# A fused attention and mixture-of-experts layer on eight cores: half 0 of x in one load and one group of the norm, its first keys in two pairs, and the FFN's first turn in two banks

## The chip, the cores and the metric

The kernel runs on the 8 cores of one Trainium2 chip, each with its own program copy and data: four sequences of 1024 tokens, two cores to a sequence, 512 tokens to a core. A core loads its whole sequence (it needs all keys and values), its own half first. Nothing is exchanged between cores. The metric is device time in microseconds, that of the slowest core.

## The reference

One layer in float32, C = 256, 16 heads of 16 channels:

```python
x = x + attn(layernorm(x))                # no mask, linear attention
x = x + ffn(layernorm(x))

# attn
q, k, v = y @ Wq.T + bq, y @ Wk.T + bk, y @ Wv.T + bv      # y = layernorm(x)
q = softmax(q, over the 16 channels of a head)
k = softmax(k, over the tokens)
state = einsum('bhnd,bhne->bhde', k, v)
out = einsum('bhnd,bhde->bhne', q, state)
out = layernorm(out) * ln_g + ln_b
return out @ Wo.T + bo

# ffn: 16 experts of 128, a router (sigmoid scores, 2 of 4 groups, 4 experts), a shared part of 512
out = sum_e combine[:, e] * relu(y @ up_e.T)**2 @ down_e.T + relu(y @ shared_up.T)**2 @ shared_down.T
```

## The kernel before, in words

The program is written out by hand, engine by engine: each engine has its own list of instructions in order, and semaphores order them against each other. Names: the 1024 tokens are two halves of 512 (half 0 is the core's own), a half is four tiles of 128 tokens. Products are made exact enough by splitting each operand into a high and a low part of a reduced float32 (w_hi and w_lo, xT_hi and xT_lo, f_hi and f_lo), so every product is three passes: high by high, low weight by high, high weight by low. The high part is a copy by ScalarE, the low part a subtraction, by GpSimd for weights and by VectorE for activations.

- Loads. SyncE (SP) issues nearly all: x_tok in four loads of 256 KB (two tiles each, semaphores x_in[0] to x_in[3]; lines 243 to 247, with the key weights raw_k in between), then the other weights. The 64 KB identity, which the transposes need, is issued by ScalarE (line 748).
- The norm of x. VectorE takes statistics (`x_stats`, line 874), means and variances (`ln_var`, 836), ScalarE a logarithm and an exponential for the root (`ln_root`, 636 and 638), VectorE refines it in a few dependent small operations (`ln_norm`, 856 to 863) and applies it (`apply`, 867, into xn); ScalarE applies tiles 1 and 7 (661). A table, LN_GROUPS, says which tiles go together: before, x0 (tiles 0, 1), x1 (2, 3), x2 (4 to 7).
- TensorE first runs matmuls of ones with no use of the result (`warm`, 298), then transposes xn (`x_turn`, 305). One bank of PSUM takes one channel half of all four tiles. ScalarE copies it to xT_hi (667), VectorE makes xT_lo (881). Then the keys (`key`, `key_pass`, 315), the queries (`query`, 344), and the same for half 1.
- Attention proper follows: softmax of the keys, x by e, state, output, projection, residual, with small products on TensorE all the way.
- The FFN begins with f_turn (458): the normed x1 is transposed in two turns of two tiles, each into one bank (FT_BANK), then f_high on ScalarE (700) and f_low on VectorE (981). The first four of 20 chunks of hidden channels (EARLY) are computed half by half (`up_by_half`, 509), so that half 0 can start while half 1 is still in its norm; `gate` (471) makes the router's logits. From there up and down products (509, 544) alternate to the end.

The order around the places that the change touches, in TensorE's list:

```python
f_turn(0)
warm(2, WARM_BANK)
up_by_half(0, range(1))
gate(0)
up_by_half(0, range(1, EARLY))
f_turn(1)
```

GpSimd (`pool`) begins with the low parts of the key and query weights, then o_bias (1177) and bv_heads (1181), which attention needs later, then the low parts of the FFN's weights (1159).

Of the kernel before, what the change touches and what calls it, by code (L numbers as in the profile page):

```python
# [14 lines left out]
F32 = mybir.dt.float32  # L15
# [15 lines left out]
LN_GROUPS = {"x0": (0, 2), "x1": (2, 4), "x2": (4, 8), "o0": (8, 10), "f0": (12, 14), "o1": (10, 12), "f1": (14, 16)}  # L31
# [17 lines left out]
def layer_kernel(nc, x, weights, rows, columns, identity, masks, out):  # L49
# [16 lines left out]
    with ExitStack() as ctx:  # L66
# [91 lines left out]
        FT_BANK = (4, 2)  # L158
# [135 lines left out]
        def _(pe):  # L294
# [4 lines left out]

            def x_turn(h):  # L300
# [8 lines left out]
            def key_pass(h, c, w, a):  # L309

                for k in range(KC):
                    pe.wait_ge(xT_lo_done if a is xT_lo else xT_hi_done, h * KC + k + 1)
                    at = K_W + k * C + c * P
                    first, last = w is w_hi and a is xT_hi and k == 0, a is xT_lo and k == KC - 1
                    mm = pe.matmul(bank[:, K_BANK[h][c], :], w[:, at:at + P], a[:, k, h * TOK:(h + 1) * TOK],  # L315
# [4 lines left out]
            def key(h):  # L320
                pe.wait_ge(k_w_hi, 1)
                if h == 0:

                    for c in range(KC):
                        key_pass(h, c, w_hi, xT_hi)
                    pe.wait_ge(k_w_lo, 1)
                    for c in range(KC):
                        key_pass(h, c, w_lo, xT_hi)
                    for c in range(KC):
                        key_pass(h, c, w_hi, xT_lo)  # L330
                else:
                    for c in range(KC):
                        key_pass(h, c, w_hi, xT_hi)
                        key_pass(h, c, w_lo, xT_hi)
                        key_pass(h, c, w_hi, xT_lo)
# [178 lines left out]
            def up_by_half(h, chunks):  # L514

                pe.wait_ge(fT_hi, h + 1)
# [44 lines left out]
            warm(16, 7)  # L561
            pe.wait_ge(var_ready, LN_ORDER["x0"] + 1)
            warm(3, 7)
# [692 lines left out]
```

## Time and profile before

| | |
|---|---|
| Median of 3 runs | 109.06 us (108.58 to 109.28) |
| The profiled execution's own time | 109.07 us |
| Its span on the slowest core (7) | 107.3 us |
| Spans of the eight cores | 106.2 to 107.3 us |
| Share of TensorE, VectorE, ScalarE, GpSimd in the span | 95%, 73%, 49%, 34% |

The time lies 1.77 us above the span: it has in it what comes ahead of the first and behind the last instruction. Matmuls are pipelined in the trace, so TensorE's 95% is not 95% of its peak; where it stands still is seen from its weight loads (PEld) and from the idle time in brackets behind a row, with the engine and line that ended it.

### The profile page before, as it was taken

To read this page: it belongs to the slowest core of one execution; us is meant where nothing else is said; L and a number is where in the kernel's file an instruction comes from. 1 tells how busy PE (TensorE), PEld (TensorE's weight loads), DVE (VectorE), ACT (ScalarE), POOL (GpSimd) and SP (SyncE) were. 2 spreads that over 40 slices of the span, in tenths; PEclk is the share of its full clock that TensorE was granted. 3 is DMA by queue.
4 is the path that set the end of the run, shared out by engine and by line. 5 is a ranking of instruction groups with operands and counts; after the bars stand their busy time and mean duration, and the time that the engine had idled before them with its cause. 6 is when DMAs were issued, how large, how long until landed. Compare 5 with 4: busy or idle time off the path is not lost.

```text
span 107.3 us, 1746 instructions; the slowest of 8 cores (106.2 to 107.3 us)
## 1 busy us (share of the span) xinstructions
PE 101.7 (95%) x598; PEld 88.4 (82%) x598; DVE 78.1 (73%) x204; ACT 52.1 (49%) x114; POOL 36.7 (34%) x35
## 2 busy tenths in 40 slices
PE   6988899999999999999999999999999999999990
PEld 6985589879999899797988888888888888888880
DVE  0279999897946788962489165996999997777481
ACT  4034728669745347645692864463646532222200
POOL 0001490459696400019200074564477530000000
PEclk9999999999999999999999999999999999999999
DMA  2989999200600700002740038899953600000005
GB/s 62 213 190 287 374 270 309 76 0 0 177 21 0 186 15 0 0 0 47 199 137 14 12 77 187 200 272 270 257 212 116 275 0 0 0 6 0 0 0 196
DMA packets 4360, 12.50 MB, mean 116 GB/s; under 512 B 624, under 2 KB 1136, under 8 KB 3968
## 3 DMA queue, kind: packets, MB, share of 16 engines
q1 hardware_dynamic: 4208, 12.33, 40.7%
q8 instruction: 5, 0.08, 0.3%
q10 hardware_dynamic: 144, 0.07, 0.2%
q14 instruction: 3, 0.02, 0.1%
HBM read 11.83 MB, written 0.56 MB: 115 GB/s over the span
## 4 chain that ended last, share of the span: by engine, by line
PE 86%; DMA 5%; DVE 3%; ACT 2%; issue 1%; SPq 0%; DVEq 0%
PE bank L509 27%; PE bank L544 23%; PE bank L387 7%; PE bank L315 6%; DMA x_tok<-x 5%; PE bank L446 3%; PE bank L344 3%; PE bank L555 3%; PE bank L298 2%; PE bank L434 2%; PE bank L471 1%; PE bank L305 1%; PE bank L379 1%; ACT f_hi L700 1%; PE bank L400 1%; PE bank L426 1%
## 5 line engine op out<-in xcount | busy, mean ns | idle before, releaser
L1159 POOL TENSOR_TENSOR w_lo<-raw_f,w_hi 128x512 fp32r<-128x512 f32 x20 | 25.7, 1295 | 35.5 <-ACT w_hi L689 22.7
L720 ACT ACTIVATE xT_hi<-bank 128x512 fp32r<-128x512 f32 x20 | 12.0, 600 | 21.7 <-DVE bank L1055 21.6
L1062 DVE TENSOR_TENSOR xT_lo<-bank,xT_hi 128x512 fp32r<-128x512 f32 x20 | 13.6, 682 | 3.4 <-ACT xT_hi L720 3.3
L509 PE MATMUL bank<-f_hi,w_hi 128*128 128x512 f32 (+1 forms) x48 | 13.5, 364 | 0.5 <-ACT f_hi L700 0.5
L509 PE MATMUL bank<-f_lo,w_hi 128*128 128x512 f32 (+1 forms) x48 | 13.3, 358 | 0.0
L509 PE MATMUL bank<-f_hi,w_lo 128*128 128x512 f32 (+1 forms) x48 | 13.1, 353 | 0.0
L689 ACT ACTIVATE w_hi<-raw_f 128x512 fp32r<-128x512 f32 x20 | 12.2, 625 | 0.0
L298 PE MATMUL bank<-ones_c 128*128 128x128 f32 x70 | 10.5, 311 | 1.3 <-DVE eps_c L1066 1.1
L1055 DVE SCALAR_TENSOR_TENSOR bank<-bank,e_chan 128x512 f32<-128x512 f32 x16 | 11.2, 699 | 0.5
L298 PEld LDWEIGHTS bank<-ones_c 128*128 128x128 f32 x70 | 9.9, 224 | 1.5 <-DVE eps_c L1066 1.1
L544 PE MATMUL bank<-xT_lo,w_hi 128*128 128x512 f32 x36 | 11.1, 389 | 0.0
L544 PE MATMUL bank<-xT_hi,w_lo 128*128 128x512 f32 x36 | 11.1, 389 | 0.0
L544 PE MATMUL bank<-xT_hi,w_hi 128*128 128x512 f32 x36 | 11.1, 389 | 0.0
L509 PEld LDWEIGHTS bank<-f_hi,w_hi 128*128 128x128 f32 x48 | 8.3, 189 | 2.0 <-ACT f_hi L700 0.9
L509 PEld LDWEIGHTS bank<-f_lo,w_hi 128*128 128x128 f32 x48 | 8.5, 188 | 1.7 <-DVE f_lo L981 0.4
L509 PEld LDWEIGHTS bank<-f_hi,w_lo 128*128 128x128 f32 x48 | 8.5, 188 | 1.3
L1051 DVE SCALAR_TENSOR_TENSOR e_chan<-bank,e_tok 128x512 f32<-128x512 f32 x8 | 5.5, 687 | 3.8 <-PE bank L509 3.8
L387 PE MATMUL bank<-e_tok,xn 128*128 128x128 f32 x64 | 7.7, 277 | 0.2 <-ACT e_tok L678 0.2
L544 PEld LDWEIGHTS bank<-xT_lo,w_hi 128*128 128x128 f32 x36 | 6.8, 188 | 1.4
L544 PEld LDWEIGHTS bank<-xT_hi,w_hi 128*128 128x128 f32 x36 | 6.8, 188 | 1.4
L544 PEld LDWEIGHTS bank<-xT_hi,w_lo 128*128 128x128 f32 x36 | 6.8, 188 | 1.4
L387 PEld LDWEIGHTS bank<-e_tok,xn 128*128 128x128 f32 x64 | 7.4, 192 | 0.5 <-ACT e_tok L678 0.5
(156 smaller groups left out, 174.3 us busy)
## 6 DMA issues: line engine op xcount, KB each, us to landing
raw_f<-weights SPq DMA_DIRECT2D x10, 512.0 KB, 8.3
e_tok<-g_dram SPq DMA_DIRECT2D x2, 1024.0 KB, 6.5
x_tok<-x SPq DMA_DIRECT2D x4, 256.0 KB, 6.1
xn<-g_dram SPq DMA_DIRECT2D x1, 1024.0 KB, 9.8
xn<-g_dram SPq DMA_DIRECT2D x1, 512.0 KB, 7.0
row_c<-rows SPq DMA_DIRECT2D x1, 392.0 KB, 7.7
raw_k<-weights SPq DMA_DIRECT2D x1, 256.0 KB, 6.8
raw_q<-weights SPq DMA_DIRECT2D x1, 256.0 KB, 7.8
```

Source lines behind the costliest of these rows:

```text
L298: pe.matmul(bank[:, at, 0:P], ones_c[:], ones_c[:], start=True, stop=True)
L315: mm = pe.matmul(bank[:, K_BANK[h][c], :], w[:, at:at + P], a[:, k, h * TOK:(h + 1) * TOK], start=first, stop=last)
L344: mm = pe.matmul(dst, a[:, k, t * P:(t + 1) * P], w[:, w_at + k * C:w_at + (k + 1) * C], start=first and n == 0, stop=n == 3 * KC - 1, ski ...
L387: mm = pe.matmul(bank[:, XE_BANK[c][k], c * P:(c + 1) * P], xn[:, t, k * P:(k + 1) * P], e_tok[:, t, c * P:(c + 1) * P], start=t == 0, sto ...
L509: mm = pe.matmul(bank[:, HID_BANKS[j % len(HID_BANKS)], tokens], w[:, at:at + P], a[:, k, tokens], start=n == 0, stop=n == 3 * KC - 1)
L544: mm = pe.matmul(bank[:, DOWN_BANKS[c], :], w[:, col:col + P], part[:, j % HB, :], start=j == 0 and n == 0, stop=j == CH - LATE - 1 and n ...
L689: a.activation(w_hi[:, f_columns(j)], f_raw(j), ACT.Copy).then_inc(f_w_hi, 1)
L720: a.activation(y_hi[:, j % HB, :], y, ACT.Copy).then_inc(y_hi_done, 1)
L1051: v.scalar_tensor_tensor(out=u[:, j % HB, :], in0=hid, scalar=0.0, in1=g_of(e), op0=ALU.max, op1=ALU.mult).then_inc(weighed, 1)
L1055: v.scalar_tensor_tensor(out=bank[:, Y_BANKS[j % YR], :], in0=hid, scalar=0.0, in1=u[:, j % HB, :], op0=ALU.max, op1=ALU.mult).then_inc(ro ...
L1062: v.tensor_tensor(y_lo[:, j % HB, :], bank[:, Y_BANKS[j % YR], :], y_hi[:, j % HB, :].bitcast(F32), ALU.subtract).then_inc(y_lo_done, 1)
L1159: g.tensor_tensor(w_lo[:, f_columns(j)], f_raw(j), w_hi[:, f_columns(j)].bitcast(F32), ALU.subtract).then_inc(f_w_lo, 1)
```

## The change

- LN_GROUPS: x0 and x1 become one group of four tiles, x0 = (0, 4). Half 0 of x comes in one load of 512 KB (a row of 4 KB for each partition instead of two of 2 KB). `ln_norm` of a group wider than two uses two wide operations with a wait between, where it had one small operation for each tile.
- The identity is issued by SP behind the load of x, and no longer by ScalarE.
- The transposes of half 0 go pair by pair of tiles, both channel halves of a pair in one bank; ScalarE and VectorE copy and subtract a pair at a time; the first keys are matmuls of 256 tokens, pair by pair within each of the three passes.
- ScalarE casts the query weights ahead of the root of half 1 and not behind it. GpSimd waits for six applied tiles ahead of o_bias.
- Warm matmuls: 14, then a wait for x, 4, a wait for the variances, 5 (it was 16, 3, 5); one fewer ahead of the first turn of the FFN.
- FFN: turn 0 writes its two channel halves into two banks (4 and 3), and each is copied when it is there; the first chunk waits for each part. Turn 1 stands one chunk earlier in TensorE's list.

The core of the diff:

```diff
-LN_GROUPS = {"x0": (0, 2), "x1": (2, 4), "x2": (4, 8), "o0": (8, 10), "f0": (12, 14), "o1": (10, 12), "f1": (14, 16)}
+LN_GROUPS = {"x0": (0, 4), "x2": (4, 8), "o0": (8, 10), "f0": (12, 14), "o1": (10, 12), "f1": (14, 16)}
-        FT_BANK = (4, 2)
+        FT_BANK = ((4, 3), (2, 2))
-            sp.dma_start(x_tok[:, 0:2, :], own[:, 0:2, :]).then_inc(x_in[0], 16)
-            sp.dma_start(x_tok[:, 2:4, :], own[:, 2:4, :]).then_inc(x_in[1], 16)
+            sp.dma_start(x_tok[:, 0:OWN, :], own).then_inc(x_in[0], 16)
+            sp.dma_start(ident_c[:], identity).then_inc(ident_in, 16)
             sp.dma_start(raw_k[:], weights[:, 0:PIECE]).then_inc(k_in, 16)
...
+            def x_turn_pair(j):
+
+                for c in range(KC):
+                    for t in (2 * j, 2 * j + 1):
+                        if c == 0:
+                            pe.wait_ge(*xn_ready(t))
+                        mm = pe.transpose(bank[:, XT_BANK[0][j], c * 2 * P + (t % 2) * P:c * 2 * P + (t % 2 + 1) * P],
+                                          xn[:, t, c * P:(c + 1) * P], ident)
+                mm.then_inc(xT_full, 1)
...
+            def key_pair(j, w, a):
+
+                pe.wait_ge(xT_lo_done if a is xT_lo else xT_hi_done, j + 1)
+                tokens = slice(j * 2 * P, (j + 1) * 2 * P)
+                for c in range(KC):
+                    for k in range(KC):
+                        at = K_W + k * C + c * P
+                        mm = pe.matmul(bank[:, K_BANK[0][c], tokens], w[:, at:at + P], a[:, k, tokens],
+                                       start=j == 0 and w is w_hi and a is xT_hi and k == 0,
+                                       stop=j == 1 and a is xT_lo and k == KC - 1, skip_group_check=True)
+                    if j == 1 and a is xT_lo:
+                        mm.then_inc(k_full, 1)
...
-                        mm = pe.transpose(bank[:, FT_BANK[j], c * 2 * P + (t % 2) * P:c * 2 * P + (t % 2 + 1) * P],
-                                          fn[:, t, c * P:(c + 1) * P], ident)
-                mm.then_inc(fT_full, 1)
+                        at = c * 2 * P * j + (t % 2) * P
+                        mm = pe.transpose(bank[:, FT_BANK[j][c], at:at + P], fn[:, t, c * P:(c + 1) * P], ident)
+                    if j == 0 or c == KC - 1:
+                        mm.then_inc(fT_full, 1)
...
+                        if n < KC and lo_ready == 1:
+                            pe.wait_ge(fT_hi, k + 1)
...
-            warm(16, 7)
+            warm(14, 7)
+            pe.wait_ge(x_in[0], 16)
+            warm(4, 7)
             pe.wait_ge(var_ready, LN_ORDER["x0"] + 1)
-            warm(3, 7)
-            pe.wait_ge(var_ready, LN_ORDER["x1"] + 1)
             warm(5, 7)
             pe.wait_ge(ident_in, 16)
-            x_turn(0)
-            key(0)
+            x_turn_pair(0)
+            x_turn_pair(1)
+            pe.wait_ge(k_w_hi, 1)
+            for j in range(2):
+                key_pair(j, w_hi, xT_hi)
+            pe.wait_ge(k_w_lo, 1)
+            for j in range(2):
+                key_pair(j, w_lo, xT_hi)
+            for j in range(2):
+                key_pair(j, w_hi, xT_lo)
             query(0)
...
-            warm(4, WARM_BANK)
+            warm(3, WARM_BANK)
             f_turn(0)
             warm(2, WARM_BANK)
             up_by_half(0, range(1))
             gate(0)
-            up_by_half(0, range(1, EARLY))
+            up_by_half(0, range(1, EARLY - 1))
             f_turn(1)
+            up_by_half(0, range(EARLY - 1, EARLY))
...
             def f_high(j):
...
+                if j == 0:
+                    for c in range(KC):
+                        act.wait_ge(fT_full, c + 1)
+                        a.activation(f_hi[:, c, 0:2 * P], bank[:, FT_BANK[0][c], 0:2 * P], ACT.Copy).then_inc(fT_hi, 1)
...
-            act.dma_start(ident_c[:], identity).then_inc(ident_in, 16)
...
+                if hi - lo > 2:
+                    then(v.tensor_tensor(r[:, 2], r[:, 1], r[:, 1], ALU.mult))
+                    last = v.tensor_tensor(r[:, 2], r[:, 2], r[:, 3], ALU.mult)
...
+            pool.wait_ge(xn_dve, 6)
```

Two places in the engines' lists. The first is VectorE's list from the first statistics of x to the low part of xT of half 0 (stats, mv and root belong to the norm; an x and a number at the end is how many of them follow each other). Before:

```order
L874 BN_STATS stats<-x_tok 128x6 x2
L836 BN_AGGR mv<-stats 128x2 x2
L839 TENSOR_SCALAR root<-mv 128x2
L874 BN_STATS stats<-x_tok 128x6 x2
L836 BN_AGGR mv<-stats 128x2 x2
L839 TENSOR_SCALAR root<-mv 128x2
L856 TENSOR_SCALAR root<-root 128x1 x2
L858 SCALAR_TENSOR_TENSOR root<-root 128x2
L863 SCALAR_TENSOR_TENSOR root<-mv,root 128x2
L867 TENSOR_SCALAR xn<-x_tok,mv,root 128x256
```

The same stretch of VectorE's list in the changed kernel, whose line numbers are its own:

```order
L914 BN_STATS stats<-x_tok 128x6 x4
L871 BN_AGGR mv<-stats 128x2 x4
L874 TENSOR_SCALAR root<-mv 128x4
L890 TENSOR_TENSOR root<-root 128x4
L891 TENSOR_TENSOR root<-root 128x4
L898 SCALAR_TENSOR_TENSOR root<-root 128x4
L903 SCALAR_TENSOR_TENSOR root<-mv,root 128x4
L907 TENSOR_SCALAR xn<-x_tok,mv,root 128x256 x3
```

The second pair's statistics came behind the first pair's, and the first pair's norm and tile 0 ahead of the second pair's norm; now all four tiles go through each step together, behind one load.

The second place is TensorE's list between the last half-0 chunk and gate(1). Before, the four transposes of turn 1 (L458, from q_tok, which holds the normed x1) and four of x1 (L481) stand behind chunk 3:

```order
L509 MATMUL bank<-f_hi,w_hi 128x256 x2
L509 MATMUL bank<-f_hi,w_lo 128x256 x2
L509 MATMUL bank<-f_lo,w_hi 128x256 x2
L458 MATMUL bank<-ident_c,q_tok 128x128 x4
L481 MATMUL bank<-ident_c,x_tok 128x128 x4
L509 MATMUL bank<-f_hi,w_hi 128x256 x2
```

In the changed kernel the same entries of TensorE's list are:

```order
L471 MATMUL bank<-ident_c,q_tok 128x128 x4
L524 MATMUL bank<-f_hi,w_hi 128x256 x2
L524 MATMUL bank<-f_hi,w_lo 128x256 x2
L524 MATMUL bank<-f_lo,w_hi 128x256 x2
L494 MATMUL bank<-ident_c,x_tok 128x128 x4
L524 MATMUL bank<-f_hi,w_hi 128x256 x2
```

The turn (now L471) moved ahead of chunk 3; x1's transposes stay directly ahead of half 1's first chunk.

## Rows read from the trace of the kernel before

**Rows 1.** Spans of two cores, from the view of all cores.

```profile
core 4: 106.2 us, clock 1.000
...
core 7: 107.3 us, clock 0.998
```

**Rows 2.** Chain that ended last, core 7: start us, us, what.

```profile
1.18 5.20 DMA x_tok<-x
...
6.41 0.77 DVE stats L874 x2
...
11.30 3.21 PE bank L315 x12
```

**Rows 3.** Timeline, core 7, start: start us, us, engine, line, operation, [idle before <-releaser].

```profile
7.50 1.19 PEld L298 LDWEIGHTS bank<-ones_c 128*128 128x128 f32 x10 [0.47 <-DVE mv L836]
...
8.25 0.16 DVE L863 SCALAR_TENSOR_TENSOR root<-mv,root 128x2 f32<-128x2 f32 x1
...
9.41 0.73 DVE L867 TENSOR_SCALAR xn<-x_tok,mv,root 128x256 f32<-128x256 f32 x2
...
10.06 1.40 DVE L874 BATCH_NORM_STATS2 stats<-x_tok 128x6 f32<-128x256 f32 x4
...
10.22 1.27 POOL L1154 TENSOR_TENSOR w_lo<-raw_k,w_hi 128x512 fp32r<-128x512 f32 x1 [9.77 <-DVE xn L867]
...
11.90 0.30 ACT L636 ACTIVATE root<-mv,eps_c 128x4 f32<-128x4 f32 x1 [0.26 <-DVE mv L836]
11.98 1.28 DVE L881 TENSOR_TENSOR xT_lo<-bank,xT_hi 128x512 fp32r<-128x512 f32 x2
12.23 0.21 ACT L638 ACTIVATE root<-root 128x4 f32<-128x4 f32 x1
...
14.43 0.30 PEld L344 LDWEIGHTS bank<-w_hi,xT_hi 128*128 128x128 f32 x2 [0.35 <-issue]
...
14.60 1.20 DVE L867 TENSOR_SCALAR xn<-x_tok,mv,root 128x256 f32<-128x256 f32 x3
...
19.20 1.30 POOL L1159 TENSOR_TENSOR w_lo<-raw_f,w_hi 128x512 fp32r<-128x512 f32 x1 [3.09 <-ACT w_hi L689]
```

**Rows 4.** Core 4: timeline of VectorE; landing of the issue at line 244.

```profile
3.84 0.75 DVE L874 BATCH_NORM_STATS2 stats<-x_tok 128x6 f32<-128x256 f32 x2 [2.79 <-DMA x_tok<-x]
...
4.99 0.75 DVE L874 BATCH_NORM_STATS2 stats<-x_tok 128x6 f32<-128x256 f32 x2
...
DMA to landing us min/median/max: 3.6/3.6/3.6
```

**Rows 5.** Timeline, core 7, around the turns of the FFN.

```profile
37.22 0.39 ACT L728 ACTIVATE w_hi<-bank 128x256 fp32r<-128x256 f32 x1 [0.85 <-PE bank L426]
...
43.78 0.60 ACT L700 ACTIVATE f_hi<-bank 128x512 fp32r<-128x512 f32 x1 [0.64 <-PE bank L458]
...
44.41 0.69 DVE L981 TENSOR_TENSOR f_lo<-bank,f_hi 128x512 fp32r<-128x512 f32 x1
...
47.53 0.60 ACT L695 ACTIVATE q_tok<-x_tok,root 128x256 f32<-128x256 f32 x1 [0.92 <-DVE root L863]
...
47.70 0.31 PEld L509 LDWEIGHTS bank<-f_hi,w_hi 128*128 128x128 f32 x2
...
49.82 0.30 PEld L509 LDWEIGHTS bank<-f_hi,w_hi 128*128 128x128 f32 x2 [0.49 <-ACT f_hi L700]
...
50.55 0.30 PEld L509 LDWEIGHTS bank<-f_lo,w_hi 128*128 128x128 f32 x2 [0.19 <-DVE f_lo L981]
...
50.78 0.31 PEld L471 LDWEIGHTS bank<-gate_parts,f_hi 128*128 128x128 f32 x2
```

**Rows 6.** Window 4 to 5 us, core 7: busy by engine, granted clock, DMA share, GB/s.

```profile
4.00:5.00 1.00, 1.00 (x8) 1.00 (x8) 0.29 (x1) 0.00 (x0) 0.00 (x0) 1.00 0.78 131
```

**Rows 7.** TensorE's weight loads of the warm matmuls, core 7: 2 to 3, 5 to 6 us.

```profile
L298 PEld LDWEIGHTS bank<-ones_c 128*128 128x128 f32 x6 | 1.4, 333 | 0.0
...
L298 PEld LDWEIGHTS bank<-ones_c 128*128 128x128 f32 x11 | 1.3, 192 | 0.0
```

More of the change, by code:

```diff
@@ L318, in key_pass, with key @@
                     mm.then_inc(k_full, 1)
[L320 to L335, printed above, removed]
+            def key():
+                for c in range(KC):
+                    key_pass(c, w_hi, xT_hi)
+                    key_pass(c, w_lo, xT_hi)
+                    key_pass(c, w_hi, xT_lo)
             def tokens_by_weights(dst, a_hi, a_lo, t, w_at, first, lo_ready=None):
@@ L571, in _ @@
             query(1)
-            key(1)
+            key()
             prepare_wo()
@@ L698, in f_high @@
             def f_high(j):
-                act.wait_ge(fT_full, j + 1)
-                a.activation(f_hi[:, :, j * 2 * P:(j + 1) * 2 * P],
-                             bank[:, FT_BANK[j], :].rearrange("p (k n) -> p k n", k=KC), ACT.Copy).then_inc(fT_hi, 1)
+                if j == 0:
+                    for c in range(KC):
+                        act.wait_ge(fT_full, c + 1)
+                        a.activation(f_hi[:, c, 0:2 * P], bank[:, FT_BANK[0][c], 0:2 * P], ACT.Copy).then_inc(fT_hi, 1)
+                else:
+                    act.wait_ge(fT_full, KC + 1)
+                    a.activation(f_hi[:, :, 2 * P:4 * P], bank[:, FT_BANK[1][0], :].rearrange("p (k n) -> p k n", k=KC),
+                                 ACT.Copy).then_inc(fT_hi, 1)
             def relu(j):
@@ L756, in _ @@
             a.activation(w_hi[:, K_W:K_W + PIECE], raw_k[:], ACT.Copy).then_inc(k_w_hi, 1)
-            x_high(0)
-            ln_root("x2")
+            for j in range(2):
+                x_high_pair(j)
             act.wait_ge(q_in, 16)
             a.activation(w_hi[:, Q_W:Q_W + PIECE], raw_q[:], ACT.Copy).then_inc(q_w_hi, 1)
-            act.wait_ge(norm_ready, 3)
+            ln_root("x2")
+            act.wait_ge(norm_ready, 2)
             x_apply(7)
-            x_high(1)
+            x_high()
             act.wait_ge(o_in, 16)
@@ L853, in ln_norm @@
                 r = root[:, :, lo:hi]
-                for n in range(hi - lo):
-                    one = slice(n, n + 1)
-                    last = v.tensor_scalar(r[:, 2, one], r[:, 1, one], r[:, 1, one], r[:, 3, one], ALU.mult, ALU.mult)
+                if hi - lo > 2:
+                    then(v.tensor_tensor(r[:, 2], r[:, 1], r[:, 1], ALU.mult))
+                    last = v.tensor_tensor(r[:, 2], r[:, 2], r[:, 3], ALU.mult)
+                else:
+                    for n in range(hi - lo):
+                        one = slice(n, n + 1)
+                        last = v.tensor_scalar(r[:, 2, one], r[:, 1, one], r[:, 1, one], r[:, 3, one], ALU.mult,
+                                               ALU.mult)
                 then(last)
@@ L875, in x_stats, with x_low_pair @@
                 then(last)
+            def x_low_pair(j):
+                dve.wait_ge(xT_hi_done, j + 1)
+                tokens = slice(j * 2 * P, (j + 1) * 2 * P)
+                v.tensor_tensor(xT_lo[:, :, tokens], bank[:, XT_BANK[0][j], :].rearrange("p (k n) -> p k n", k=KC),
+                                xT_hi[:, :, tokens].bitcast(F32), ALU.subtract).then_inc(xT_lo_done, 1)
             def x_low(h):
@@ L979, in f_low @@
                 at = slice(j * 2 * P, (j + 1) * 2 * P)
-                dve.wait_ge(fT_hi, j + 1)
-                v.tensor_tensor(f_lo[:, :, at], bank[:, FT_BANK[j], :].rearrange("p (k n) -> p k n", k=KC),
-                                f_hi[:, :, at].bitcast(F32), ALU.subtract).then_inc(fT_lo, 1)
+                dve.wait_ge(fT_hi, KC + j)
+                if j == 0:
+                    for c in range(KC):
+                        last = v.tensor_tensor(f_lo[:, c, at], bank[:, FT_BANK[0][c], 0:2 * P],
+                                               f_hi[:, c, at].bitcast(F32), ALU.subtract)
+                else:
+                    last = v.tensor_tensor(f_lo[:, :, at], bank[:, FT_BANK[1][0], :].rearrange("p (k n) -> p k n", k=KC),
+                                           f_hi[:, :, at].bitcast(F32), ALU.subtract)
+                last.then_inc(fT_lo, 1)
             def route_scores():
@@ L1079, in _ @@
             ln_var("x2")
-            x_low(0)
+            for j in range(2):
+                x_low_pair(j)
             ln_norm("x2")
```

29 lines of the change are left out of this document (15 added, 14 removed).

## The prediction

> **What bounds the kernel now.** I read the spans of the cores first, then the chain of work that ended last, then the timeline of the slowest core, 7, where the chain leaves TensorE. The eight spans run from 106.2 to 107.3 us [rows 1], and the chain is TensorE for 86% of the span; from 51.86 us to 104.56 us it never leaves it. So only what happens ahead of the first matmul with real data, and the places where TensorE stands still, can move the end. There are two such stretches.
>
> The first is the start. The chain is: second load of x, issued at 1.18, lands 5.20 later at 6.38; statistics from 6.41; first keys from 11.30; first queries from 14.51 [rows 2]. I call the start of the last statistics s. On core 7 s is 6.41, on core 4 it is 4.99 [rows 3, 4], and the spans (107.3 and 106.2) are s plus 100.9 and plus 101.2: what a core loses here it keeps to the end, and the measured time is that of the core on which x lands last. On core 4 nothing waits for the second load, which had landed 3.6 us after its issue at 1.2, thus at 4.8 [rows 4]: there VectorE, busy with the first pair's statistics and variances for 1.15 us (3.84 to 4.99), sets s. The second stretch is the FFN's turns at 43 to 51 us, where TensorE waits for f_hi and f_lo in each half [rows 5].
>
> **The start, part by part.** All times here are after s.
>
> (a) Landing. One load carries what two carried, and the identity's 64 KB no longer run beside x but behind it. No row shows a 512 KB load with empty engines, so I bound it. From above: the second load's own worst landing, 6.38, as the last byte of x is the same byte, with the same raw_k behind it. From below: core 4's 4.8. Both were reached with the identity in the way (its 128 packets of 512 B ended after about 4 us) and with one more issue of 0.4 us ahead of the last bytes. Between 4 and 5 us the engines moved only 131 GB/s at a share of 0.78 [rows 6], so the tail of x sits where the weights begin to compete with it. At that rate the 64 KB that no longer run ahead are 0.5 us, and they now keep raw_k that much further behind. I take 5.9 for the slowest of eight cores, also a third of the way from the worst to the best: s = 5.93, a gain of 0.48. The ends are 4.8 (gain 1.6) and 6.7 (loss 0.3, as one load can also land worse than two).
>
> (b) The norm of four tiles. Half 1 shows the group of four: statistics from 10.06 for 1.40, ScalarE's logarithm at 11.90 and its exponential to 12.44, thus 1.84 and 2.38 after the first [rows 3]. Then four dependent small operations of 0.16 (8.25) and some 0.04 between, and the first tile 0.08 behind the last of them: 3.08. Three tiles of VectorE come at 0.33 to 0.37 each (9.41, 0.73 for two), the last ends at 4.15. Before, it ended at 3.7 (9.41 + 0.73 - 6.41): the group costs 0.45 here, since the first pair's norm no longer lies ahead of the landing.
>
> (c) Keys in pairs. ScalarE applies tile 1 (3.20 to 3.80), casts the key weights (to 4.3; 0.60 is ScalarE's time for 128x512, as at 43.78 [rows 5]) and splits pair 0 from 4.40 to 5.01. TensorE adds 0.14 (11.16 to 11.30 before) and begins keys at 5.15, against 4.89 before. But before, the second half of xT_hi was awaited inside the first pass: 12 matmuls of 512 took 3.21, where 12 at 0.227 are 2.73. Now 24 matmuls of 256 at 0.117 (the queries' 12 in 1.43) are 2.8, and no wait should fall in them: pair 1 is split at 5.51, and TensorE reaches it at 5.62; w_lo comes from GpSimd, 1.27 behind the cast (10.22), at 5.62, and is wanted at 6.08; xT_lo of pair 0 and 1 (0.64 each, VectorE free at 5.98 behind the statistics of half 1, offset 1.92 from 10.06 to 11.98) are there at 6.62 and 7.26, wanted at 7.0 and 7.5. Keys end at 7.95. The queries' first weights were loaded at 14.43, 8.02 after s; now at 7.95, and w_lo of the queries (cast to 6.0, split by 7.4) is not late. Gain 0.07; say 0.1. If the cover of the split fails (half 1 of x landing after 10.4 would hold VectorE's statistics) each 0.1 costs 0.1.
>
> (d) GpSimd's new wait for six tiles. Behind it are o_bias, bv_heads and the first FFN split, 0.86 + 0.99 + 1.30; they would start at about s + 9.2 instead of 7.9. The split waited until 19.20 for ScalarE (3.09 idle) anyway [rows 3], so nothing behind moves, and prepare_wo asks for o_bias only at 21 us. What it may give: VectorE's three tiles took 1.20 beside GpSimd, 0.40 each, against 0.36 without [rows 3]. They end at 9.2, when the queries have TensorE until 9.4. Zero. The Trainium skill, page "SBUF — State Buffer", section on the shared port between VectorE and GpSimd, says that the second of two conflicting operations is blocked fully until the first ends; by that an estimate would be up to 0.86 freed for VectorE. The rows show 0.04 a tile, not a block, and the sum goes by the rows.
>
> (e) Warming. It was 19 matmuls, then 5 after x1's variance; now 14, a wait for x, 4, a wait for the variance, 5. The weight loads of TensorE show 333 ns each up to 4 us and 192 ns after, [rows 7] at a granted clock of 1.00, the upper level, in every stretch of the first 20 us; the gap of 0.47 us ahead of the last warm matmuls did not bring the slower pace back (10 loads in 1.19) [rows 3]. The new gaps are about 0.1, 0.85 and 0.5. Nothing, unless the 0.85 matters (rival C).
>
> Start: 0.48 + 0.1 = 0.58.
>
> **The FFN's turns.** Half 0: ScalarE copied both channels in 0.60 from 43.78 and TensorE went on at 44.43; now channel 0 is ready after 0.39 (a 256-wide copy, 37.22 [rows 5]) while channel 1 is turned, so the first products start some 0.4 earlier. But the chain then asks for f_lo, and VectorE started f_low at 44.41 with no idle time ahead of it (the residual of half 1 kept it until 44.31). In two pieces it ends at about 45.05 against 45.10. Gain 0.05; the warm matmul taken out pays only for the earlier turn.
>
> Half 1: the turn is moved one chunk forward. Before, from the first weight load of chunk 3 (47.70) to gate(1) (50.78) it is 3.08 us, of which 0.49 is the wait for f_hi and 0.19 that for f_lo on the weight-load side [rows 5], with some latency that does not pipeline, 0.79 in all beside 2.29 of work (0.74 for the chunk, 0.43 for each group of four transposes, 0.69 for the next chunk). Now the turn stands at 47.70, but its tile 3 comes from ScalarE only at 48.13 (47.53 + 0.60): TensorE waits 0.36, less the first transpose. Then chunk 3 and x1's turn (1.17) cover the copy (48.70 to 49.30) and f_lo (to 50.02, wanted at 50.13). Gate(1) starts at 50.35: gain 0.43. The routing on VectorE starts from gate(1) and its end (57.79) is used at 58.05, so both shift alike and the gain reaches the FFN. Bounds: 0.15, if ScalarE's tile is late by 0.3, and 0.6.
>
> **Sum.** 0.58 + 0.05 + 0.43 = 1.06 us. The profiled execution took 109.07 at a span of 107.3, and the median of the runs is 109.06, so 108.0.
>
> **Rivals.** A: x lands no earlier, 6.38. Only 0.1 + 0.48 is left: 108.5. For it: the same bytes, the same tail, a time set by the worst of eight cores. Against: the identity is out of the way. B: x lands early, about 5.0, on all cores: 1.4 + 0.1 + 0.48 = 2.0 us, but half 1 of x (its statistics began at 10.06 [rows 3] and need its loads) then holds VectorE's second statistics for some 0.3: 107.3. In a sentence of its own: the Trainium skill, page "DMA: Bandwidth & Descriptors", section "Anatomy of one DMA", gives 2.0 us plus bytes at 436 GB/s, an estimate of 3.2 us from issue to landing for 512 KB, thus 3.96. By that rule this is case B or better; the 256 KB loads here took 3.9 and 5.2 on core 7 where the rule has 2.6 [rows 2], so the trace speaks against it. C, slower: TensorE's matmuls fall back to the 333 ns pace in the gap of 0.85 ahead of the variances, as they ran before 4 us. Then 5 warm matmuls take 2.2 instead of 1.2 and hold up the turns by 0.5, the eight turns cost 0.9 more, the first keys 0.7: 2.1 lost against 1.06 won, 110.1. It decides once the gap exceeds what the clock bears; the gap of 0.47 did not. D, slower: one load of x lands later than two, past 7.4 (all four tiles now wait for the slowest engine and no statistics run ahead); at 7.6 it is 1.2 - 0.58 = 0.6 lost, 109.7. E: the FFN edit gives nothing because the turn only waits elsewhere: 108.5, inside A.
>
> **Chances.** The forecast's case 0.42, A and E together 0.30, B 0.18, C 0.04, D 0.06. The range must hold 8 in 10: from B's 107.2 to the pessimistic side of A, 109.0. A change of 1% (1.09 us) is about what a measurement of this kernel can tell from none; the forecast sits on that border. Half of its case, B, and a little of A go below 107.97: faster 0.43. C and half of D's upper end go over 110.15: slower 0.05. The rest, 0.52, lies within.
>
> **What the changed profile would show.** The statistics of x as one group of four, starting below 6.2 on every core; keys starting 5.1 after it without a wait on xT or w_lo until the queries, 7.95 after it; the first turn of the FFN in half 1 with a wait of about 0.3 for ScalarE's tile, and no wait for f_hi and f_lo behind it; gate(1) 2.65 after the first weight load of that turn; no granted clock below 1.00 and no 333 ns weight loads after the warming. I am wrong if x lands elsewhere than at 5.9, which is the least certain term, or if a half-rate TensorE shows behind the waits.

## The result and the profile after

| | before | changed |
|---|---|---|
| Median of four runs each, same chip | 108.97 us (108.58 to 109.28) | 107.46 us (107.27 to 107.69) |
| Ratio | | 0.9864, 95% interval 0.9826 to 0.9902 |
| Profiled execution: own time, slowest span | 109.07, 107.3 us | 107.43, 105.6 us |

The forecast was 108.0 with a range of 107.2 to 109.0: the time is in the range, 0.54 below the forecast and 0.16 above that of rival B. The forecast gain was 1.06 us, and 1.64 came (109.07 to 107.43). By the intervals the change is a gain of 1.0 to 1.7%.

The spans of the cores are all 0.9 to 2.1 us shorter than before. These two answer to [rows 1]:

```profile
core 1: 105.6 us, clock 1.000
...
core 4: 104.6 us, clock 0.996
```

The 0.996 of core 4 is a mean over the span: its granted clock, a share of the upper level, reads 1.00 up to 103 us and falls only in the last 1.6 us, behind TensorE's last matmul (101.9).

The slowest core is now core 1, where it was core 7. Its chain of work that ended last (start us, us, what) answers to [rows 2]:

```profile
1.05 8.29 PE bank L298 x46
10.56 3.11 PE bank L326 x24
13.67 1.44 PE bank L356 x12
...
42.39 0.88 DVE x_tok L1007 x2
43.26 0.72 DVE f_lo L1029 x2
```

The chain no longer begins with a load of x: it begins with the warm matmuls (46 records, two for each of the 23) and reaches the first real data at 9.2 us. The timeline of the same core, its start (start us, us, engine, line, operation, idle before with its releaser), and behind it the landing of the load at line 243:

```profile
3.36 5.80 PEld L298 LDWEIGHTS bank<-ones_c 128*128 128x128 f32 x35
...
5.02 1.41 DVE L914 BATCH_NORM_STATS2 stats<-x_tok 128x6 f32<-128x256 f32 x4 [3.98 <-DMA x_tok<-x]
...
8.18 1.05 DVE L907 TENSOR_SCALAR xn<-x_tok,mv,root 128x256 f32<-128x256 f32 x3
...
9.07 0.91 PEld L306 LDWEIGHTS bank<-ident_c,xn 128*128 128x128 f32 x8
9.15 1.40 DVE L914 BATCH_NORM_STATS2 stats<-x_tok 128x6 f32<-128x256 f32 x4
...
10.53 1.01 PEld L326 LDWEIGHTS bank<-xT_hi,w_hi 128*128 128x128 f32 x8 [0.55 <-issue]
...
13.32 1.05 DVE L907 TENSOR_SCALAR xn<-x_tok,mv,root 128x256 f32<-128x256 f32 x3
13.39 0.31 PEld L356 LDWEIGHTS bank<-w_hi,xT_hi 128*128 128x128 f32 x2
```

```profile
DMA to landing us min/median/max: 4.3/4.3/4.3
```

So s, the start of the last statistics, is 5.02, where it was 6.41 [rows 3]; tile 0 is applied from 8.18 and ready about 0.4 later, but the transposes begin only at 9.07, since the last warm matmuls still run; keys at s + 5.51, queries at s + 8.37.

TensorE's weight loads of the warm matmuls between 6 and 7 us, first on core 1, then on core 7 (count, then ns min/median/max; they answer to [rows 7]):

```profile
L298 PEld LDWEIGHTS bank<-ones_c x7: 270/333/333, 5.7 to 7.0; 128*128 128x128 f32 x7
```

```profile
L298 PEld LDWEIGHTS bank<-ones_c x10: 192/192/192, 5.9 to 6.9; 128*128 128x128 f32 x10
```

On the slowest core the slow pace lasts until 7 us, on core 7 it was over by 6. The window of that microsecond on core 1 (busy by engine with counts, granted clock, DMA share, GB/s) reads 1.00 for the clock, the upper of its two levels:

```profile
6.00:7.00 1.00, 1.00 (x7) 1.00 (x7) 0.93 (x7) 0.06 (x1) 0.00 (x0) 1.00 1.05 320
```

The FFN's turns on core 1, which answer to [rows 5]:

```profile
43.02 0.40 PEld L524 LDWEIGHTS bank<-f_hi,w_hi 128*128 128x128 f32 x2
...
44.02 0.30 PEld L524 LDWEIGHTS bank<-f_lo,w_hi 128*128 128x128 f32 x2 [0.38 <-DVE f_lo L1029]
44.25 0.30 PEld L484 LDWEIGHTS bank<-gate_parts,f_hi 128*128 128x128 f32 x2
...
46.73 0.14 PEld L471 LDWEIGHTS bank<-ident_c,q_tok 128*128 128x128 f32 x1
...
47.04 0.31 PEld L471 LDWEIGHTS bank<-ident_c,q_tok 128*128 128x128 f32 x3 [0.17 <-ACT q_tok L726]
47.32 0.30 PEld L524 LDWEIGHTS bank<-f_hi,w_hi 128*128 128x128 f32 x2
...
48.47 0.30 PEld L524 LDWEIGHTS bank<-f_hi,w_hi 128*128 128x128 f32 x2
...
49.00 0.30 PEld L524 LDWEIGHTS bank<-f_lo,w_hi 128*128 128x128 f32 x2
49.23 0.31 PEld L484 LDWEIGHTS bank<-gate_parts,f_hi 128*128 128x128 f32 x2
```

The waits of 0.49 for f_hi and 0.19 for f_lo in half 1 are gone. What stands in half 1 is 0.17 for ScalarE's tile, and ahead of it a short wait for VectorE's: the turn starts at 46.73, 2.48 after the first gate, where chunk 3 before stood 2.32 after it (45.38 to 47.70), because VectorE's tile is ready only at 46.68:

```profile
46.27 0.41 DVE L907 TENSOR_SCALAR q_tok<-x_tok,mv,root 128x256 f32<-128x256 f32 x1
```

In half 0 the first products start early, but the low part is awaited for 0.38 (44.02).

Stretch by stretch, slowest core before (7) against slowest core after (1):

| stretch | before | after | difference |
|---|---|---|---|
| start of the span's count to s | 6.41 | 5.02 | -1.39 |
| s to the first queries | 8.02 | 8.37 | +0.35 |
| queries to VectorE's first applied tile of the FFN | 27.99 | 27.99 | 0 |
| that tile to gate(1) | 8.36 | 7.85 | -0.51 |
| gate(1) to the end | 56.5 | 56.4 | -0.15 |
| sum | 107.3 | 105.6 | -1.7 |

The last 0.15 us can't be credited to the change: over the eight cores this stretch takes 56.38 to 56.63 us before and 56.37 to 56.60 after. The other cores of the changed kernel also take 28.0 us from their queries to that tile, except core 7 with 28.5 (see e6).

### The profile page after: what moved, and what is told of

Same layout as the page of the kernel before. It is cut to its first block, busy times and chain, and to the rows that moved or that the text cites. A ratio compares the mean times of both kernels' runs of the same rounds, so it can differ in the third digit from the quotient of the medians.

```text
span 105.6 us, 1753 instructions; the slowest of 8 cores (104.6 to 105.6 us)
## 1 busy us (share of the span) xinstructions
PE 101.1 (96%) x606; PEld 89.9 (85%) x606; DVE 76.3 (72%) x198; ACT 51.6 (49%) x113; POOL 36.5 (35%) x35
## 4 chain that ended last, share of the span: by engine, by line
PE 90%; DVE 4%; ACT 3%; issue 1%; DVEq 0%
PE bank L524 26%; PE bank L560 23%; PE bank L298 8%; PE bank L399 7%; PE bank L326 3%; PE bank L356 3%; PE bank L571 3%; PE bank L338 3%; PE bank L446 2%; PE bank L458 2%; PE bank L484 2%; PE bank L391 1%; PE bank L412 1%; PE bank L438 1%; ACT xe L674 1%; PE bank L511 1%
## 5 line engine op out<-in xcount | busy, mean ns | idle before, releaser
L298 PE MATMUL bank<-ones_c 128*128 128x128 f32 x66 | 11.0, 338 | 1.1 <-DVE eps_c L1118 1.1
L298 PEld LDWEIGHTS bank<-ones_c 128*128 128x128 f32 x66 | 10.6, 252 | 1.1 <-DVE eps_c L1118 1.1
```

The source lines that it names most:

```text
L298: pe.matmul(bank[:, at, 0:P], ones_c[:], ones_c[:], start=True, stop=True)
```

## The experiments

Twelve kernels ran, in three groups, each group on a chip of its own with the kernel before beside it, so ratios to before are compared, not times. The rows of each are those of one execution.

### 1 to 4: the parts, added one by one to the kernel before

**e1_ident**: only the identity is moved.

```diff
             sp.dma_start(x_tok[:, 2:4, :], own[:, 2:4, :]).then_inc(x_in[1], 16)
+            sp.dma_start(ident_c[:], identity).then_inc(ident_in, 16)
...
-            act.dma_start(ident_c[:], identity).then_inc(ident_in, 16)
```

> Only the identity moves: SP issues it behind the two loads of x, the two loads and the groups of the norm stay as before. Theory 1 (the identity's 64 KB in small packets beside x hold x up): the second load of x lands on the slowest core 0.5 to 1.0 us earlier than the 6.38 of the kernel before (5.4 to 5.9), the start of the last statistics moves with it as far as VectorE allows (it is busy 1.15 us behind the first load), time 0.4 to 0.8 us lower. Rival (it is the one large load that lands early, the identity has no part): second load at 6.1 to 6.4 on the slowest core, time within 0.2 us of before.

**e2_one_load**: only the two loads are made one; the identity stays beside it on ScalarE, the norm stays in groups of two (and both groups wait for the one load).

```diff
-            sp.dma_start(x_tok[:, 0:2, :], own[:, 0:2, :]).then_inc(x_in[0], 16)
-            sp.dma_start(x_tok[:, 2:4, :], own[:, 2:4, :]).then_inc(x_in[1], 16)
+            sp.dma_start(x_tok[:, 0:OWN, :], own).then_inc(x_in[0], 16)
```

> Only the loads are merged: half 0 of x in one load of 512 KB, the identity still issued by ScalarE beside it, the norm still in two groups of two tiles. Theory 1 (identity in the way): it lands at 5.7 to 6.4 on the slowest core, and since the first pair's statistics now wait for it too, the second pair's start 1.15 us behind it, at 6.9 to 7.5: time 0.5 to 1.1 us higher than before. Rival (one load lands early by itself): lands at 4.0 to 5.1, second statistics at 5.2 to 6.2, time 0.2 to 0.5 us lower.

**e3_both_loads**: both of these edits together, groups of two kept.

> One load of 512 KB and the identity behind it, all else as before (norm in two groups, keys of 512 tokens, FFN as before). Landing on the slowest core as in the changed kernel, 4.9 to 5.1. If the landing alone were the gain, the time would be 1.1 us lower. By the chain on VectorE (first pair's statistics, variances and halved variances are 1.15 us ahead of the second pair's statistics) the second statistics start at 6.1 to 6.25 on the slowest core instead of 6.41, and only 0.2 to 0.3 us is gained: then the group of four is what turns the early landing into time.

**e4_ffn_only**: only the FFN's edits (two banks for turn 0, turn 1 one chunk earlier, one warm matmul fewer).

> Only the FFN's part of the change (turn 0 in two banks, turn 1 one chunk earlier, one warm matmul fewer), the start as before. From the first applied tile of f0 on VectorE to gate(1): 8.36 us before, 7.85 by the changed kernel's rows. Theory: this 0.5 us reaches the end, time 0.4 to 0.6 us lower. Rival (the routing or the loads that follow take it back): time within 0.2 us of before.

Measured (landing is from the issue at 0.7 us to the landing, least to most of the eight cores; last stats is the latest s of the eight):

| kernel | first load of x lands | last stats | slowest span | ratio to before |
|---|---|---|---|---|
| before | 3.1 to 4.3 (256 KB) | 6.41 | 107.3 | 1 |
| e1_ident | 2.6 to 2.7 (256 KB) | 5.78 | 106.7 | 0.9966 (0.9923 to 1.0009) |
| e2_one_load | 4.1 to 5.9 (512 KB) | 7.77 | 108.6 | 1.0140 (1.0065 to 1.0216) |
| e3_both_loads | 3.2 to 4.2 (512 KB) | 6.15 | 106.9 | 0.9968 (0.9934 to 1.0002) |
| e4_ffn_only | 2.9 to 3.8 (256 KB) | 6.54 | 106.9 | 0.9941 (0.9904 to 0.9978) |

e1 and e2 show what holds x back: with the identity's 64 KB behind x, the first load lands in 2.6 to 2.7 us on all eight cores; with it beside, the same load takes 2.9 to 4.3 (before and e4). Which property of the identity's load does it, its small packets or its own queue, no run separates. One load with the identity still beside it is slower than two. e3 then has the early landing of the changed kernel, and gains only a third of a per cent.

Against what was expected: e1's s came as in theory 1 (5.78), its time by the ratio only 0.4 us lower, with an interval that does not exclude zero. e2 lost more than theory 1 had (1.5 us). e3 came as expected (landing 5.00, s 6.15), and e4 too, with 0.6 us.

The rows of e3 show why its early landing gains so little. VectorE on core 7:

```profile
5.00 0.75 DVE L873 BATCH_NORM_STATS2 stats<-x_tok 128x6 f32<-128x256 f32 x2 [3.96 <-DMA x_tok<-x]
5.79 0.25 DVE L835 BATCH_NORM_AGGREGATE mv<-stats 128x2 f32<-128x6 f32 x2
6.15 0.74 DVE L873 BATCH_NORM_STATS2 stats<-x_tok 128x6 f32<-128x256 f32 x2
```

All of half 0 has landed at 5.00, but the second pair's statistics wait until 6.15 behind the first pair's variances: these 1.15 us are what core 4 showed before [rows 4]. In the changed kernel the group of four starts its statistics at the landing, so there the early landing turns into an early s. The group of four was not run without the pairs of keys and the new order of ScalarE; what these do is read from rows, below. e4 brought tile to gate(1) to 7.85 us (7.85 to 7.86) on all eight cores, the value of the changed kernel.

### 5 to 8: the changed kernel less one part

**e5_ffn_undone**: the changed kernel with the FFN's edits undone.

> The changed kernel with the FFN's part undone, so the start's part alone (load, identity, group of four, key pairs, warming, GpSimd's wait). Theory: start and FFN add up; with 0.5 us of FFN taken back the time is 0.9 to 1.2 us below the kernel before, ratio 0.990 to 0.992, and the queries start 8.1 to 8.4 after s on the slowest cores as in the changed kernel. Rival (the early landing is worth less by itself, the parts help each other): under 0.6 us below before.

Ratio 0.9886 (0.9826 to 0.9946), and queries 8.1 after s on the cores with the latest s, as expected; the time is 1.25 us below before by the ratio, where 0.9 to 1.2 was expected. With e4 the two parts sum to 1.73%, against 1.36% for both together; the intervals are wider than that difference. So about two thirds of the gain is the start and one third the FFN, as far as these intervals can tell.

**e6_warm_2** and **e7_warm_12_2_3**: fewer warm matmuls.

```diff
-            warm(5, 7)
+            warm(2, 7)
```

> The changed kernel with the last warm matmuls before the transposes cut from 5 to 2. In the changed kernel TensorE is still at them when tile 0 and 1 of xn are ready on six of eight cores: the transposes begin 3.76 to 4.45 after s instead of 3.56, the keys 5.23 to 5.9 instead of 5.15. Theory 2 (the warm matmuls hold the transposes): transposes begin 3.6 to 3.7 after s, keys at 5.1 to 5.25, time 0.2 to 0.3 us below the changed kernel on the slowest core. Rival (an idle TensorE runs its transposes and keys at the slow pace, 333 ns a weight load): keys end later than 8.4 after s, time 0.3 or more above the changed kernel.

In e7 the three counts are 12, 2 and 3 in place of 14, 4 and 5.

> The changed kernel with 12, 2 and 3 warm matmuls in the three places instead of 14, 4 and 5. Theory 2: as with 2 at the end, keys 5.1 to 5.25 after s, 0.2 to 0.3 us below the changed kernel. Rival (the pause of TensorE while it waits for x and for the variances leaves it at the slow pace): weight loads of 333 ns in the transposes or the first keys on some cores, keys end 0.5 to 2 us later there, and the time is above the changed kernel.

In e6 the transposes began at s + 3.68 on all eight cores and the keys at s + 5.22 on seven, in e7 too. Core 7 of e6, whose s of 5.12 is close to that of the changed kernel's slowest core:

```profile
5.12 1.40 DVE L914 BATCH_NORM_STATS2 stats<-x_tok 128x6 f32<-128x256 f32 x4 [4.07 <-DMA x_tok<-x]
...
8.79 0.99 PEld L306 LDWEIGHTS bank<-ident_c,xn 128*128 128x128 f32 x8 [0.83 <-issue]
```

Here TensorE stands idle before the transposes, where in the changed kernel it was still at the warm matmuls 4.05 after s: the 0.3 us at the start of the slowest core was the warm matmuls' own. Idle gaps of 0.58 to 0.81 us in e7's warming did not bring 333 ns back. Yet the time is not lower: the ratios are 0.9846 (0.9784 to 0.9908) and 0.9871 (0.9787 to 0.9955), and e8 below, on the same chip with all the warm matmuls, has 0.9843. Theory 2 was right on the stretch and missed the time. Core 3 of e6, with queries already at 12.48, shows one place where it went:

```profile
20.26 0.63 ACT L720 ACTIVATE w_hi<-raw_f 128x512 fp32r<-128x512 f32 x1 [2.49 <-DMA raw_f<-weights]
...
21.61 0.42 PEld L391 LDWEIGHTS bank<-ident_c,e_chan 128*128 128x128 f32 x4 [1.03 <-ACT e_chan L704]
```

ScalarE's third split of the FFN's weights stands ahead of the key exponents in its list. On this core its load lands at 20.2 us, and TensorE then waits 1.03 us for the exponents. The changed kernel's core 7 waits 0.69 there. This does not befall every early core: in e6 the split starts between 18.3 and 20.5 us and TensorE waits on three cores (0.45 to 1.03), in the changed kernel on one. In this execution of e6 the slowest core is one on which other loads were late: core 4, where the key weights were awaited for 0.92 us and half 1 of x for 1.19.

**e8_no_pool_wait**: the changed kernel without GpSimd's new wait.

```diff
-            pool.wait_ge(xn_dve, 6)
```

> The changed kernel without GpSimd's wait for six applied tiles ahead of o_bias. Theory (nothing on the path): time within 0.15 us of the changed kernel, VectorE's three tiles of half 1 1.20 us instead of 1.05, and the second transposes of TensorE not later. Rival (GpSimd blocks VectorE's tiles): the tiles take 1.9 us or more and the time rises by 0.3 us or more.

Ratio 0.9843 (0.9775 to 0.9912). Two rows of core 0 of this run, VectorE's three tiles and GpSimd beside them:

```profile
12.80 1.20 DVE L907 TENSOR_SCALAR xn<-x_tok,mv,root 128x256 f32<-128x256 f32 x3
13.11 0.75 POOL L1226 TENSOR_SCALAR o_bias<-ones_c,col_c 128x128 f32<-128x128 f32 x2 [0.90 <-issue]
```

The three tiles take 1.20 here beside GpSimd, and 1.06 to 1.27 over the eight cores, where the changed kernel has 1.05 to 1.06 on all (13.32 above): the wait buys up to 0.2 us that nothing on the path asks for. The theory held, as far as the intervals tell.

### 9 to 12: what splits the rest

**e9_turn_only**: e5 with turn 1 moved one chunk earlier and nothing else of the FFN's part.

```diff
-            up_by_half(0, range(1, EARLY))
+            up_by_half(0, range(1, EARLY - 1))
             f_turn(1)
+            up_by_half(0, range(EARLY - 1, EARLY))
```

> The changed kernel with one part of its FFN edits left: the turn of half 1 stands one chunk earlier in TensorE's list; turn 0 is in one bank again, copied by one instruction, with four warm matmuls ahead. It splits the 0.51 us that the FFN part was seen to be worth (8.36 to 7.85 us from VectorE's first applied f tile to the second gate). Theory 1: the moved turn gives the whole gain of half 1 (5.40 to 4.98 us between the gates) and the bank edit the 0.09 of half 0, so tile to second gate is 7.9 to 8.0 us here. Rival: the bank edit, by starting half 0's chunks earlier, also lets the half-1 turn meet its operands at another moment, so that the turn alone gives 0.2 or less (8.15 or more). Time: 107.5 to 107.7 against 108.2 without any of the FFN part, 107.46 with all of it.

Tile to gate(1) took 7.93 to 7.95 us on all eight cores (2.96 to gate(0), 4.98 to 4.99 from there). The moved turn is 0.41 of the FFN's 0.51, the two banks 0.10. Ratio 0.9875 (0.9851 to 0.9900). Theory 1 held.

**e10_split_later**: e6 (two warm matmuls at the end) with the FFN's third split behind the key exponents in ScalarE's list.

```diff
-            f_split_hi(2)
             k_exponent(0)
             e_out(0)
             k_exponent(1)
+            f_split_hi(2)
```

> The changed kernel with the last warm matmuls cut from five to two, and ScalarE's third split of the FFN weights moved from ahead of the first exponent of the keys to behind the second. In the changed kernel and in the run with two warm matmuls, the cores on which x landed early waited up to 2.49 us on ScalarE for that split's load (landing near 20.2 us), with the exponents queued behind it, and TensorE then waited 0.7 to 1.0 us for them. Theory 1: this wait is what holds the early cores; with the split moved, no core's TensorE waits over 0.3 us for the key exponents at 19 to 22 us, the cores with queries at 12.5 us end at spans of 104.0 to 104.6, and the time is set by the core with the latest queries, thus 107.1 to 107.4. Rival 1: the load is late for its next user too, so the wait moves to GpSimd's split or to the first FFN chunk and the spans stay at 105 to 106. Rival 2: the slowest core is one on which half 1 of x lands late (queries at 13.4 or later), which this doesn't touch: its wait is gone on the early cores, but the time is 107.5 to 107.7 as before.

Ratio 0.9885 (0.9862 to 0.9909), if anything slower than the changed kernel, and no theory had the cause right (the spans, 105.2 to 106.3, are close to rival 1's). The wait was removed as meant: no core's TensorE waits 0.3 us or more for e_chan. But all eight cores now take 28.5 us from queries to the first f tile, where five of e6's cores took 28.0. ScalarE and VectorE on core 7:

```profile
23.56 0.64 ACT L720 ACTIVATE w_hi<-raw_f 128x512 fp32r<-128x512 f32 x1
24.08 1.07 ACT L812 ACTIVATE q_tok<-q_tok 128x1024 f32<-128x1024 f32 x1
...
25.18 1.22 DVE L954 TENSOR_REDUCE q_sum<-q_tok 128x64 f32<-128x1024 f32 x1 [1.32 <-ACT q_tok L812]
```

The split's 0.6 us now stand directly ahead of the queries' exponent, and VectorE waits 1.32 for it where most cores of the other kernels wait 0.79. I had filled one hole by pushing a full-length instruction onto the path of the query softmax. A place where ScalarE is idle and no exponent queues behind the split was not tried.

**e11_ident_beside**: the changed kernel with the identity issued by ScalarE at the start again (the e1 edit, reversed).

> The changed kernel with the identity issued by ScalarE at the start again, beside the load of x, and no longer by SP behind it. Theory 1 (the identity's 128 small packets beside x are what holds x's load back; seen as 4.1 to 5.9 us from issue to landing with it beside, 3.2 to 4.2 without it): the load of 512 KB lands 4 to 6 us after its issue, s is about 6 on most cores and the slowest at 6.5 to 6.9, the slowest span is 106.8 to 107.3, the time 108.6 to 109.2: more than the whole gain of the start is lost. Rival (the landing varies by the group of cores that share the memory, and the order of issue matters little): landings of 3.2 to 4.3 as in the changed kernel, s at most 5.1, time within 0.2 us of the changed kernel's.

Ratio 1.0022 (0.9992 to 1.0051): the whole gain is gone, that of the FFN's edits, which are still in it, too. The load of x landed 3.8 to 7.3 us after its issue. The slowest core, 5, its landing and then its VectorE:

```profile
DMA to landing us min/median/max: 7.3/7.3/7.3
```

```profile
8.03 1.41 DVE L914 BATCH_NORM_STATS2 stats<-x_tok 128x6 f32<-128x256 f32 x4 [6.98 <-DMA x_tok<-x]
```

Theory 1 held in direction and was too mild in size: it had the worst s at 6.9 and the time at 109.2 at most, where the ratio gives 109.4. Four cores (0, 3, 4, 7) landed at 3.8 to 4.1, as if nothing lay beside; the loss is in the others, and the time is that of the worst.

This run also has the longest idle gaps of all in the warming. TensorE's weight loads on core 5:

```profile
8.05 0.97 PEld L297 LDWEIGHTS bank<-ones_c 128*128 128x128 f32 x8 [1.58 <-DMA x_tok<-x]
9.90 1.19 PEld L297 LDWEIGHTS bank<-ones_c 128*128 128x128 f32 x10 [0.89 <-DVE mv L871]
```

Behind a gap of 1.58 us, and another of 0.89, the loads still follow each other every 0.12 us: the slow pace (one every 0.21) did not come back.

**e12_two_loads**: the changed kernel with half 0 of x in two loads of 256 KB, the identity behind both, the norm still one group of four. The statistics of tiles 2 and 3, and TensorE's second stretch of warm matmuls, wait for the second load.

```diff
-            sp.dma_start(x_tok[:, 0:OWN, :], own).then_inc(x_in[0], 16)
+            sp.dma_start(x_tok[:, 0:2, :], own[:, 0:2, :]).then_inc(x_in[0], 16)
+            sp.dma_start(x_tok[:, 2:4, :], own[:, 2:4, :]).then_inc(x_in[1], 16)
```

> The changed kernel with half 0 of x in two loads of 256 KB again, the identity behind both; the norm stays one group of four tiles, the statistics of tiles 0 and 1 start at the first load and those of tiles 2 and 3 at the second. It tells what merging the loads gives by itself. Theory 1 (merging is worth nothing in bandwidth; only the identity's place matters): the second load lands at about the same moment as the single load did, 4.0 to 5.1 us, and since two statistics are already done, the variances come some 0.7 us earlier than with one load on cores where the first load leads by that much: the time is 107.0 to 107.5. Rival (the second issue, 0.4 us later, and twice the descriptors of half the size hold the last byte back): second landing at 4.9 to 5.8 on the slowest core as in the run with the identity alone moved (its second loads landed 3.0 to 4.6 after issue), variances no earlier than with one load, time 107.5 to 108.0.

Ratio 0.9902 (0.9874 to 0.9929), beside e9 on the same chip at 0.9875, and e9 lacks 0.1 us of the FFN's part: the merge is worth some 0.4 us, with intervals that overlap. The second load landed at 4.2 to 6.0 us, where the single load had all four tiles there at 3.9 to 5.0. Core 1, VectorE's first statistics and the landing of the second load:

```profile
3.37 0.75 DVE L915 BATCH_NORM_STATS2 stats<-x_tok 128x6 f32<-128x256 f32 x2 [2.32 <-DMA x_tok<-x]
6.01 0.75 DVE L915 BATCH_NORM_STATS2 stats<-x_tok 128x6 f32<-128x256 f32 x2 [1.90 <-DMA x_tok<-x]
```

```profile
DMA to landing us min/median/max: 4.8/4.8/4.8
```

The last byte comes a microsecond later than in one load, but two statistics are done by then, and keys on this core begin at 10.58. In the changed kernel's slowest core they begin at 10.53, but there the warm matmuls hold them; with one load and no such hold they begin at 10.20 (core 7 of e9, s 4.97). So on such a core one load is 0.4 us better, about what the ratios say. In this execution the slowest cores are 6 and 0 (106.7 and 106.2), where queries began at 13.79 and 13.96; on core 0 half 1 of x was awaited for 2.49 us. The worst landing is the rival's, and the time, 108.1 by the ratio, just above both ranges.

## Why the prediction was right or wrong

**Direction, and which stretches move: right.** The gain lies in the start and in the FFN's turns, the rest of the program took its time as before (27.99 us against 27.99 between them).

**The number: in the range, but not by the forecast's case.** The case that I gave 0.42 put x at 5.9 and did not happen. What happened is rival B's landing, to which I gave 0.18, and B's time of 107.3 came so close partly by luck: it charged 0.3 us for half 1 of x, which cost the slowest core nothing, and had nothing for the warm matmuls, which cost 0.36.

**(a) Landing: the mis-sized term.** I put the slowest landing at 5.9 and the gain at 0.48; x had landed at 5.0 and the gain in s was 1.39. Rival B's landing (about 5.0 on all cores) is what happened: s was 3.93 to 5.07 on the eight cores. My interpolation lay a third of the way from worst to best because I charged the identity by its bytes, 0.5 us at the rate of [rows 6]. e1 to e3 show that its place costs more than its bytes: 3.1 to 4.3 against 2.6 to 2.7 us for 256 KB of x, and with 512 KB 4.1 to 5.9 against 3.2 to 4.2; in e11 up to 7.3. I had the number for it in front of me in part: the first load of core 7 took 3.9 us for 256 KB, with only the identity beside it and the loads that follow behind. The Trainium skill, page "DMA: Bandwidth & Descriptors", section "Anatomy of one DMA", gives 2.0 us plus bytes at 436 GB/s, as a fit for loads issued from GpSimd, where these come from SyncE; by that an estimate of 3.2 us for 512 KB. Four of the eight cores agree (3.2 to 3.3), the slowest took 4.3. I had weighed this rule against the two loads of before, which had the identity beside them.

**(b) The norm of four: right.** First tile begun s + 3.08 forecast, 3.16 measured (8.18); last tile ended at 4.15 forecast, 4.21 measured. Between s and the queries the group of four and the pairs of keys nearly cancel: where nothing else holds them (e6), keys begin 0.36 later after s than before (5.22 against 4.86), and the passes take 0.30 less (2.86 against 3.16 to the queries).

**(c) and (e): the warm matmuls, wrong.** I forecast keys at s + 5.15, queries at s + 7.95 and nothing for the warming. On the slowest core they came at 5.51 and 8.37; keys to queries took 2.86 against my 2.80, so the passes by pairs were right and 0.36 of the miss of 0.42 lies ahead of the first key. I had read the pace on core 7 alone, and [rows 7] show it only at 2 to 3 and 5 to 6 us: there the last load of 333 ns starts at 4.2. On other cores of the kernel before it lasted past 6 us (cores 2 and 5), and in the changed kernel until 7 on core 1. At 333 ns, 23 warm matmuls last longer than at 192, and the early x met their tail. e6 shows the size: with three fewer, transposes at s + 3.68 and keys at s + 5.22, 0.07 from the forecast. The fall back to the slow pace that rival C feared did not occur ahead of the queries in any run, not even behind 1.58 us of idling (e11). This step made the queries 0.42 later than forecast, and the landing gave 0.91 more than forecast.

**(d) GpSimd's wait: right**, worth nothing (e8). My sentence on the page "SBUF — State Buffer" of the Trainium skill, whose section on the port has the second operation blocked until the first ends, would have made it worth up to 0.86 if these two operations were conflicting ones; the rows show no block, but 0.15 on the core above and at most 0.21 on another.

**FFN: right in size, one wait left out.** Half 1: 0.43 forecast, 0.42 measured between the gates (5.40 to 4.98); half 0: 0.05 forecast, 0.09 measured. f_hi and f_lo in half 1 are not awaited. The wait for ScalarE's tile was 0.17, where I had 0.36 less the first transpose, but I had the turn start at once, and it first waits some 0.16 for VectorE's tile; the two misses cancel. e9 confirms that the moved turn carries the gain.

**What I left out.** Half 1 of x cost the slowest core nothing (9.15, no idle ahead), but on four earlier cores VectorE waits 0.3 to 0.8 us for it, and on core 7 the FFN's third weight load takes back 0.5: s spreads over 1.1 us, the spans over 1.0, yet they are not the same order (core 7: s 4.07, span 105.3; core 4: s 3.93, span 104.6). The rule that I read from two cores, span is s plus 101, holds only while no later load is the bound.

**What stays open.** Half 1 of x, raw_k and raw_q land late on some cores and not on others, on different ones in each run (queries at s + 8.07 to s + 9.93 over the cores of e9), and no run here shows why. The changed kernel's profile was taken once; its slowest core does not have such a late load, the slowest cores of e6, e9, e10 and e12 have. That such loads are why e6 and e7 gained no time is therefore argued from one execution each, not shown.

## What to carry to other kernels

A wait that several cores reach at different times is moved by what is put beside its load: issue a small, many-packet load behind the one load that the whole chain waits for, and join the serial steps behind it in the same change, since the early landing alone gave a third of a per cent. Before a serial term is charged with a pace or a landing, read it on all eight cores, not on the slowest of one profile. When an early start is won, look for the next load issued at a fixed time: here it took back 0.5 us on one early core of the changed kernel, and 1 us on one of e6.

## What the runs showed of the hardware

- 64 KB in 128 packets of 512 B, issued from another queue at the same moment, delayed a 512 KB load from 3.2 to 4.3 us (changed kernel) to as much as 7.3 us on the worst core (e11), and left it at 3.8 to 4.1 on four others.
- TensorE's weight loads keep 333 ns until 4 to 7 us after the start of the span, a different time on each core and in each run, at a granted clock that reads 1.00. After that idle gaps up to 1.58 us (e11, core 5) did not bring it back.
